# A DLRM tower on one core: masked copies of x0 placed by DMAs instead of GpSimd, and another order of work at the start

## The diff under test

- **Masked copies.** POOL no longer makes `diag_sb`. It is now 2 x 4 blocks large, is zeroed once by DVE, and for each chunk SP issues 8 DMAs (one for each user of a block, `diag(t, k)`), each of which puts 16 partitions' columns of x0 in their place in all four blocks. They stand in SP's stream between the 12th and the 13th of the 20 copies to `b_sb`. The zeroes stay, because each DMA writes only its own partitions. The DMAs wait for `x0c_ready` and for PE's products of the chunk two before.
- **Gathers.** POOL now only gathers: chunk 1's ten right behind chunk 0's, then each pair's 20 in a row as soon as DVE has split the pair before.
- **W1.** The three pieces are turned one after the other ahead of x0; the second goes into four other banks (`w1_banks[1]`), and the third piece's load is issued ahead of f0's. DVE makes all low parts ahead of its first split.
- **Filler matmuls.** `warm_up(n)` issues n bf16 matmuls of 512 columns whose result is overwritten: 9 after W1, then 1, 2 and 3 at three later places.
- **Chunk 1's x0** is turned in chunk 0, after step 0 (FIRST_TURN_AT), its rows `a_sb` after step 2. Chunk 0's products for x1 stand at FIRST_Z0_AT = (6, 8, 10, 11, 13, 14, 15), its splits at 12 to 15, and its turns at 16 and 18.
- **First group of a chunk.** PE waits for `x1_hi`, and for `x1_lo` only ahead of the third matmul.

The diff, cut:

```diff
-GATHER_AT, GATHER_STEPS = 3, 21
-PACED_FROM, PACED_BY = 5, 0.6
+FIRST_TURN_AT, FIRST_A_AT = 0, 2
+FIRST_Z0_AT = (6, 8, 10, 11, 13, 14, 15)
+WARM_UPS = (9, 1, 2, 3)
-FIRST_SPLIT_AT = (11, 12, 13, 14)
-X0_TURN_AT = (15, 17)
+FIRST_SPLIT_AT = (12, 13, 14, 15)
+X0_TURN_AT, FIRST_X0_TURN_AT = (15, 17), (16, 18)
...
-        w1_banks = v_ps + a_ps
+        w1_banks = [v_ps + a_ps, [pair_ps, x1_ps, turn_ps, s_ps], v_ps + a_ps]
...
+            def diag(t, k):
+                c = 4 * t + k
+                sp.wait_ge(x0c_ready, c + 1)
+                if c >= 2:
+                    sp.wait_ge(s_done, SUBS * (c - 1))
+                for b in range(SB):
+                    sp.dma_start(diag_sb[b:128:SB, c % 2, :, b, :],
+                                 x0c[b:128:SB, c % 4, :, :]).then_inc(diag_in[c % 2], 16)
...
+                    if q == SHIFT_BUFS:
+                        diag(t, k)
...
             for n in range(2):
-                if n == 1:
-                    pool.wait_ge(x0t_ready, 1)
                 for i in range(FQ):
...
+            for pair in range(1, PAIRS):
+                if pair > 1:
+                    pool.wait_ge(e_split, pair - 1)
...
-                        nc.gpsimd.tensor_tensor(
-                            diag_sb[:, s % 2, :, :],
-                            x0c[:, (k - 1) % 4, s:s + 1, :].broadcast_to([128, SB, F0 + 1]),
-                            mask.rearrange("p (b a) -> p b a", a=1).broadcast_to([128, SB, F0 + 1]),
-                            ALU.mult).then_inc(diag_ready, 1)
...
+            nc.vector.memset(diag_sb[:, :, :, :, :], 0.0).then_inc(diag_zeros, 1)
             low_w1(0)
+            low_w1(1)
+            low_w1(2)
...
+            def warm_up(n):
+                for _ in range(n):
+                    nc.tensor.matmul(x1_ps[:, :], sel_sb[:, ON_IDB:ON_IDB + 128], sel_sb[:, 0:COLS], start=True, stop=True)
+            for p in range(len(W1_PIECES)):
+                turn_w1(p)
             pe.wait_ge(consts_in, 32)
+            pe.wait_ge(w1_lo_ready, 8)
+            warm_up(WARM_UPS[0])
             turn_first(0)
+            warm_up(WARM_UPS[1])
...
+                if low_ready:
+                    pe.wait_ge(x1_lo_ready, low_ready)
                 return nc.tensor.matmul(to, low, w_high, start=False, stop=True)
...
-                            pe.wait_ge(x1_lo_ready, 4 * t + k + 1)
+                            pe.wait_ge(x1_hi_ready, 4 * t + k + 1)
...
-                        pe.wait_ge(diag_ready, before + 1)
+                            pe.wait_ge(diag_in[(k - 1) % 2], 16 * SB * ((4 * t + k - 1) // 2 + 1))
```

More of the change, by code:

```diff
@@ L87, with z0_at, x0_turn_at @@
 SEL_COLS = IDB + 128
+ON_3 = SEL_F
+ON_IDB = ON_3 + IDB - SEL_3
+ON_COLS = ON_3 + SEL_COLS - SEL_3
+def z0_at(t, k):
+    return FIRST_Z0_AT if 4 * t + k == 0 else Z0_AT
+def x0_turn_at(t, k):
+    return FIRST_X0_TURN_AT if 4 * t + k == 0 else X0_TURN_AT
 def s_at(k):
@@ L378, in _ @@
             pool.wait_ge(eye_in, 16)
-            def gather(pair, step):
-                if step == 0:
-                    if not isinstance(pair, int) or pair > 1:
-                        pool.wait_ge(e_split, pair - 1)
-                    nc.gpsimd.tensor_tensor(ids_now[:, :, :], ids_sb[:, bass.ds(pair, 1), :],
-                                            table_rows_sb[:, :, :], ALU.add).then_inc(ids_moved, 1)
-                    return
-                if isinstance(pair, int) and pair == 1 and step > PACED_FROM:
-                    pool.wait_ge(v_done, 1 + int(PACED_BY * (step - 1 - PACED_FROM)))
-                for i in range(FH * (step - 1) // (GATHER_STEPS - 1), FH * step // (GATHER_STEPS - 1)):
+            for pair in range(1, PAIRS):
+                if pair > 1:
+                    pool.wait_ge(e_split, pair - 1)
+                nc.gpsimd.tensor_tensor(ids_now[:, :, :], ids_sb[:, pair:pair + 1, :],
+                                        table_rows_sb[:, :, :], ALU.add).then_inc(ids_moved, 1)
+                pool.wait_ge(ids_moved, pair)
+                for i in range(FH):
                     rows = 128 if FH + i < F0 else XH
@@ L847, in last_block, with columns_of_x0, rows_of_x0 @@
                     mm.then_inc(y_done, 1)
+            def columns_of_x0(k):
+                for s in range(SUBS):
+                    mm = nc.tensor.matmul(turn_ps[:, F0 * s:F0 * (s + 1)], x0t[:, k % 4, 128 * s:128 * s + 128],
+                                          sel_sb[:, ON_3:ON_3 + F0], start=True, stop=True)
+                mm.then_inc(x0c_done, 1)
+            def rows_of_x0(k):
+                nc.tensor.matmul(pair_ps[0:3 * F0, :], sel_a, x0t[:, k % 4, :],
+                                 start=True, stop=True).then_inc(a_done, 1)
             def slot(t, k):
```

139 lines of the change are left out of this document (61 added, 78 removed).

## The computation

```
for W in (f0, f1, f2):                       # 128 maps each
    z   = einsum('bfd,bgd->bfgd', x0, xk)    # xk = x0 at first
    cur = einsum('bpd,pm->bmd', z, W)        # x1, x2, x3
    outs.append(cur); xk = cur
h = concat([sum over d of concat(outs), dense_ctx])
y = relu(relu(h @ W1t + b1) @ W2t + b2) @ W3t
```

## The kernel as it stood

| | us |
|---|---|
| median of 3 runs | 708.94 (708.28 to 708.96) |
| the profiled execution's own time | 706.03 |
| span of its instructions | 704.3 |
| of it before chunk 0's first group (PE) | 38.2 |
| chunks 0 to 14 | 38.2 to 651.1 |
| chunk 15 and the last steps | 651.1 to 704.3 |

### Profiler output for the unedited kernel

How to read it: one execution, slowest core, us unless ns; L and a number is a source line. 1 busy time by engine, 2 the same in 40 slices (tenths; PEclk the granted TensorE clock), 3 DMA queues, 4 the chain that set the end, 5 groups by cost and what they waited for, 6 DMA issues and landing times.

```text
span 704.3 us, 11656 instructions
## 1 busy us (share of the span) xinstructions
PE 673.9 (96%) x3569; PEld 489.3 (69%) x3569; DVE 616.7 (88%) x1412; ACT 498.5 (71%) x1663; POOL 254.7 (36%) x247
## 2 busy tenths in 40 slices
PE   3787999999999999999999999999999999999998
PEld 0365677667777887767777778666776787777777
DVE  1579899999999877999999887899999887899991
ACT  3156678778786657878786657778787666787882
POOL 5674817148512707126710713406831000111020
PEclk9799999999999999999999999999999999999999
DMA  7630121203020210202111020110302020030000
GB/s 227 229 80 23 36 62 22 74 3 96 4 82 11 51 47 4 82 12 63 39 49 42 15 84 4 48 46 22 78 11 83 1 66 28 0 92 1 1 1 2
DMA packets 23411, 33.85 MB, mean 48 GB/s; under 512 B 7815, under 2 KB 10615, under 8 KB 22966
## 3 DMA queue, kind: packets, MB, share of 16 engines
q1 hardware_dynamic: 18230, 31.84, 14.7%
q0 software_dynamic: 5120, 1.29, 2.0%
HBM read 9.13 MB, written 0.00 MB: 13 GB/s over the span
## 4 chain that ended last, share of the span: by engine, by line
PE 60%; DVE 19%; issue 8%; ACT 3%; DMA 0%; SPq 0%; DVEq 0%
DVE sums L684 9%; PE x_ps L921 9%; PE v_ps L777 8%; PE v_ps L779 6%; PE v_ps L778 6%; PE a_ps L777 6%; PE a_ps L779 6%; PE a_ps L778 6%; PE s_ps L891 4%; PE s_ps L980 3%; ACT scaled L451 2%; DVE scaled L627 2%; DVE sums L673 1%; DVE scaled L617 1%; DVE z_sb L657 1%
## 5 line engine op out<-in xcount | busy, mean ns | idle before, releaser
L451 ACT ACTIVATE scaled<-a_ps,x0c 128x128 f32<-128x128 f32 x1216 | 350.3, 379 | 132.6 <-PE a_ps L779 125.7
L684 DVE SCALAR_TENSOR_TENSOR sums<-v_ps,x0c,sums 128x128 f32<-128x128 f32 x768 | 214.9, 340 | 33.3 <-PE v_ps L779 33.2
L777 PE MATMUL v_ps<-w_hi,x_hi 128*128 128x512 f32 x320 | 175.9, 550 | 8.5 <-DVE e_parts L573 4.5
L393 POOL DMA_INDIRECT e_sb<-in_tables,ids_now x140 | 165.5, 1182 | 41.1 <-issue 39.2
L409 POOL TENSOR_TENSOR diag_sb<-x0c,eye_sb 128x320 f32<-128x320 f32 x64 | 61.1, 955 | 316.4 <-PE s_ps L980 316.1
L779 PE MATMUL v_ps<-w_hi,x_lo 128*128 128x512 f32 x320 | 127.0, 397 | 0.0
L778 PE MATMUL v_ps<-w_lo,x_hi 128*128 128x512 f32 x320 | 126.5, 395 | 0.0
L777 PE MATMUL a_ps<-w_hi,x_hi 128*128 128x512 f32 (+1 forms) x320 | 124.2, 388 | 0.0
L779 PE MATMUL a_ps<-w_hi,x_lo 128*128 128x512 f32 (+1 forms) x320 | 123.1, 385 | 0.0
L778 PE MATMUL a_ps<-w_lo,x_hi 128*128 128x512 f32 (+1 forms) x320 | 123.1, 385 | 0.0
L921 PE MATMUL x_ps<-z_sb,w_sb 117*128 117x512 f32 (+1 forms) x210 | 108.0, 595 | 0.5 <-DVE z_sb L657 0.5
(11 more groups left out here) (112 smaller groups left out, 635.7 us busy)
## 6 DMA issues: line engine op xcount, KB each, us to landing
b_sb<-a_sb SPq DMA_DIRECT2D x300, 78.0 KB
w_sb<-in_w SPq DMA_DIRECT2D x1, 2496.0 KB
e_sb<-in_tables,ids_now POOLq DMA_INDIRECT x140, 2.6
s_sb<-in_w SPq DMA_DIRECT2D x2, 1024.0 KB, 5.1
wt_sb<-in_wt SPq DMA_DIRECT2D x1, 768.0 KB
s_sb<-in_w SPq DMA_DIRECT2D x1, 512.0 KB, 9.9
wt_sb<-in_wt SPq DMA_DIRECT2D x1, 512.0 KB
w_raw<-in_w0a SPq DMA_DIRECT2D x1, 409.5 KB
```

The lines of the kernel that those rows point to most:

```text
L393: pool.indirect_dma_start(out=e_sb[0:rows, i, :], out_offset=None, in_=tables, in_offset=bass.IndirectOffsetOnAxis(ap=ids_now[0:rows, 0, i ...
L451: last = nc.scalar.activation(scaled[:, s % 2, to, j, :], bank[:, j * MAPS:(j + 1) * MAPS], ACT.Copy, scale=x0c[:, k % 4, s, lo + j:lo + j ...
L684: nc.vector.scalar_tensor_tensor(out=sums[:, s % 2, j, :], in0=v_ps[n % 2][:, j * MAPS:(j + 1) * MAPS], scalar=x0c[:, k % 4, s, lo + j:lo ...
L777: nc.tensor.matmul(to, high, w_high, start=True, stop=False)
```

## Timing with the edit

Change in run time: -1.3%.

The changed kernel took **699.1 us** (median of 4 runs, 696.64 to 702.25) beside 708.61 for the kernel before (4 runs, 707.78 to 708.96): a ratio of 0.987, with a 95% interval of 0.983 to 0.991, so 9.5 us faster. The forecast was 693.4 with a range of 687.5 to 702.0. The side was right and the time lay in the range, 5.7 us above the forecast. The profiled execution took 698.06, with a span of 696.2.

A forecast was written before the change was run, and what follows sets the result against it. DVE was taken to bound chunks like 2 and 6, PE chunk 5. Savings of 6.2 + 3 + 6.3 = 15.5 us took the profiled 706.03 to 690.5; with 2.9 for the median, 693.4, range 687.5 to 702.

The forecast's parts named there:

- DVE's stretch: Chunks after chunk 0: without POOL's masked copies, DVE's instructions beside them are no longer stretched; 6.3 us saved, between 3 and 8.
- rival (b): Chunks 2 and 3 of every four: PE waits replace DVE's freed time, only start and chunk 0 gain; 699.7 us, chance 0.09.
- The start: Up to the first finished group: full clock, earlier first product, chunk 1's x0 turned later; 6.2 us saved of 38.2.
- a_sb at 22.0, first product near 23.5: In the start: a_sb ready at 22.0 us instead of 22.27 if the clock stays full, first product near 23.5.
- Rival (a): Start or chunk 0: PE's clock falls all the same, 4 to 6 us less gained; 698.5 us, chance 0.18.
- lands by 30.7: In the start: the last of chunk 1's ten gathers, issued by 29.3 us, lands by 30.7; its split takes 1.4.
- Chunk 0: First chunk: full clock at its head, no DVE wait for gathers; 39.8 us instead of 42.8, 3 saved, 0 to 5.
- Theory (3): Made after the result: chunk 0's length follows from arrival of chunk 1's x0 and next pair's gathers; sooner start becomes waits.
- The signs I gave: Trace after: first group at 31 to 32.5 us, clock full between 20 and 31, chunk 0 of 38 to 41, DVE unstretched.
- The slack of 1.8 us: Least slack left for copies to `b_sb` after eight more SP DMAs: 8.1 us of slack take 6.3.
- SP's part: SP's eight added DMAs per chunk, taken at 0.79 us each, fit the slack and delay no product.
- Rival (c): SP's DMAs are dearer and steps 12 to 15 wait for `b_sb`; 704 us at 1.3 each, 756 at 1.87; chance 0.10.

The follow-up runs named there:

- the masks alone: Kernel before with only the masked copies moved from GpSimd to SP's DMAs, select tile packed closer; 702.66 us, ratio 0.993.
- the doubled copies: Kernel before with every masked copy on GpSimd made twice, the second into an unread buffer; 722.09 us, ratio 1.021.
- changed, again: The changed kernel timed and profiled once more, without any edit; 699.98 us, ratio 0.988.
- chunk 0 as before: Changed kernel with chunk 1's x0 turned ahead of the first group again and chunk 0's steps of before; 697.35 us, ratio 0.985.
- late loads later: Changed kernel with late weights' loads waiting for chunk 1's gathers in place of chunk 0's; 698.07 us, ratio 0.987.
- the last two kernels: "chunk 0 as before" plus masked copies and late loads behind chunk 0's copies: 697.44 us; the same, chunk 0's turns at 16 and 18: 697.65 us.
- the doubled masks: Changed kernel with each of a chunk's eight mask DMAs issued twice, the second into an unread buffer; 712.96 us, ratio 1.009.
- gathers wait: Changed kernel with the old wait of chunk 1's gathers for chunk 0's x0 put back; 703.3 us, ratio 0.993.

## Looking back

### Why the prediction came out as it did

**DVE's stretch: right in mechanism, 6.3 for 4.4.** The stretch of chunk 1 to the end gave 5.5, but the masked copies alone gave 4.4; the other us goes with the step of the turn. The 6.6 us that I read for the three lines were a little too many: with nothing stretched their means are 1217, 685 and 683 ns, above the medians that I subtracted, and their busy time fell by 1.4, 2.7 and 1.6 us, 5.7 in all. With the smaller lines 8.9 us of stretch went, and half of it was on the path (of the 18.6 that the doubled copies added, 14.8 were). By chunk, the masks alone gave 0.7 and 0.8 us in chunks 2 and 10, at most 0.6 in the others, and nothing to speak of in 1, 6 and 12, though the changed kernel's trace is shorter by 1.0 in chunk 1 and by 1.1 in chunk 12. In the changed kernel's trace chunk 2 is as long as before, 39.9, though DVE is busy 0.6 us less. That is not rival (b), since the masks alone and the kernel without fillers have 39.2 there; what takes its place in some traces wasn't found. Chunk 5 was unchanged, as predicted.

**The start: right in kind, 6.2 was 2.2 too large** by the cut at the first group, which came at 34.2 for 31.6, 2.6 late. The first step that failed is "a_sb at 22.0, first product near 23.5": it started at 25.81. Of these 2.3 us, 0.9 is the split, which I had held for fixed at 18.01, and the rest is work at half clock and three fillers between two selects. The seven rounds of 1.08 then follow as forecast, and so does the rounding. Rival (a), a fall of the clock all the same, came between 22 and 27 us in seven of the ten traces that have the fillers; but it fell on the selects and fillers more than on the rounds, and with the fillers cost about 1.4 us where I had put 2 to 3.

The second step that failed is "lands by 30.7": chunk 1's gathers were split at 32.96. By my own measure, the finished first group, this one counts by itself: the third matmul was to come at 32.8 and came at 35.19 (38.82 before), so 3.6 us were saved and not 6.2. An earlier first group alone would hardly have helped: in "changed, again" it came 1.1 us sooner and the third matmul, at 34.93, only 0.3. `x1_lo` was 0.3 us late at that matmul (0.4 predicted) only because the first group was late too.

**Chunk 0: the step that failed.** Predicted -3, measured +1.5. I took three local defects (clock at the head, a wait for gathers, a wait for the split) and subtracted them. The first two did go. But my 39.8 stood on "DVE's 34.6 us plus some 3 us in which DVE waits for the first blocks", and both numbers moved:

| DVE in chunk 0, us | forecast | measured |
|---|---|---|
| busy | 34.6 | 37.0 |
| idle at the head, before the first product | 3 | about 3.1 |
| waits for `b_sb` (1.26 and 1.61) | 0 | 2.9 |
| all other waits | 2.2, left over from 39.8 | 1.3, of it 1.09 for PE behind the last split |
| sum | 39.8 | 44.3 |

DVE's work grew by 2.4 us because the change moved work across the cut: chunk 0's `x1_lo` (L698), part of the sum over d that follows it (L703) and the end of chunk 1's split now run behind the first group, about 1.1 us, and with the later turn DVE is further on when chunk 1 begins (chunk 1 holds 34.8 us of DVE's work, and 36.4 with "chunk 0 as before"). The waits for `b_sb` I had put at nothing. The first comes from writing chunk 1's rows two steps into the chunk, the second from the masked copies on SP. That the first is real "late loads later" shows, where it grew to 4.0 us; what the second costs by itself stays open, as said there.

I had also booked the 3.5 us of split and turn as saved in the start, while the same work in chunk 0 was to cost 1.0. The right quantity was start and chunk 0 together: 81.0 before, 78.4 after, with 71.8 as my forecast. "Chunk 0 as before" points the same way, 35.9 and 41.5. Theory (3), made after the result, is only half right: chunk 1's gathers do hold the first group, but the next pair's held nothing in the changed kernel (split at 59.75 without a wait). They did hold DVE in the last two kernels, for 6.85 and 2.33 us.

**The signs I gave.** The means fell to within 6 ns of the medians, chunk 5 stayed. The clock was full from 19.7 to 23.1 and from 26.5 on, rounds of 1.08 us came from the second on, chunk 0 was not 38 to 41 us, and of the chunks like 2 and 3 only the latter were shorter every time. "The forecast is wrong if the first group starts after 34": it did, at 34.2. "No wait of the products for `b_sb`" was wrong: 3.0 us by the profile, 1.26 of it in chunk 0, and the 1.61 us of step 13 behind the masks. The slack of 1.8 us, read in chunk 1, was not chunk 0's.

**SP's part: dearer in place, cheaper in price.** The masks' DMAs take a median of 0.595 us and 0.64 with the gap (5.10 us for 8), below the 0.79 that I took. They landed in 1.8 us. Pieces of 160 bytes cost nothing visible here. Rival (c) was real but not reached, as the doubled masks show (1.009).

**The clock** is the likeliest cause of the spread of the changed kernel's runs: chunk 0 took 4.7 us more with 10.2 us at 1.2 GHz in it, and 1.8 and 1.4 more with 6.8 (no fillers; late loads later). It is not shown for all: the 13 runs of the kernel before took 708.10 at a mean of 0.998 and 706.48 at 0.988, and those with "gathers wait" are not in its order either. Nor does the order say which comes first, since the clock fell behind waits of PE. By the profiled executions the forecast missed by 7.4 us (8.1 saved for 15.5). That my range held the time owes something to luck: its upper end was set by rivals (a) and (b), and most of what I missed is neither, but chunk 0. The Trainium skill ("TensorE: Matmul & The Clock Gate", The HAM clock gate) says that the moments of judging are not tied to a kernel's start. The runs of one kernel, 696.62 to 701.77, are in keeping with that, but no run varies those moments.

**Still open:** why the first split came late, what makes the clock fall again once it has risen, what the masked copies' place costs in chunk 0, what lengthens chunk 2 in some traces, why two masked copies stretch DVE three times as much as one, and whether the least sum of start and chunk 0 (75.6) can be had in every run.

### What to carry to other kernels

- A pipeline's first stage can't be costed by taking waits off its length. Write down when each of its inputs lands, from the kernel's start, and what work the change moves across the cut on every engine; sum start, first stage and the one after it.
- Time that a GpSimd instruction adds to DVE's is read as mean less median by shape; about half of it (4.4 of 8.9 us) came back when the work went to DMAs. Doubling a suspected cost shows its path at once.
- A queue with room for eight more transfers may not have it for sixteen: read the slack at the tightest chunk, the first one included.
